# One step's delay for the weights' preparation, and a new order of work, in the first stage of a one-core language-model layer

## The chip, the cores and the metric

One core of a Trainium2 chip runs the whole program. The metric is the device time of one execution in microseconds. A kernel is run several times and the median is taken; one further execution is recorded by the hardware profiler.

## What is computed

One transformer layer on 4 sequences of 1024 token ids. It embeds the tokens, runs a gated linear attention with 12 heads and then a mixture of 15 routed experts and one shared one. The part that matters here is the beginning, cut from the reference:

```python
h = segm_table[segment_label] + pos + token_table[ids]          # 4096 tokens x 192
x_norm = rmsnorm(layernorm(h)) * ln_w
latent = silu(x_norm @ w_comp)                                  # 4096 x 128
params = (latent @ w_reso).reshape(B, L, 12, 4)
gate   = clip(1.2 * sigmoid(amp0 * amp2 * cos(phase1 - phase3) * temperature) - 0.1, 0.05, 0.95)
decay  = clip(0.3 + 0.65 * sigmoid(head_decay), 1e-5, 0.999)
# experts, used much later: fc1_w (16, 192, 384), fc1_b, ln_w, ln_b, fc2_w (16, 384, 192), fc2_b
```

The experts' weights are not used in the first stage. They are only prepared there. fc1 is scaled by 64 and split into a high and a low half in 16 bits. fc2 is scaled by the experts' layer-norm weight, its columns' mean is taken off, and it is split in the same way; the layer-norm bias times fc2 goes into a bias table.

## The kernel before

The program has three stages with barriers between them: `prepare`, `attend`, and the experts. The change lies in `prepare` alone. Each engine runs its own list of instructions in order, written out by hand, and waits on semaphores for the others.

`prepare` has a software pipeline of 11 steps (`STEPS = NG + 3`). Tokens come in 8 groups (`NG`) of 512; the 16 experts come in 8 pairs (`PER = 2`). A call such as `tile(2)` inside step n means group n - 2, and a call such as `centre(n - 1)` means pair n - 1. What each engine does in step n, in its order:

- **GpSimd**: `norm(n)`, six small operations for the two norms' factors; four gathers of group n + 2 from the token table (L387), into one of two buffers; the diagonals of two experts (L397); the low half of fc1 of the first expert of pair n (L406).
- **VectorE**: the position added to the gathered tokens (L759); the second half of xT copied from PSUM (L765); x1 of group n - 1 (L770); h of group n, which needs TensorE's one-hot matmul of the segments (L778); its statistics (L783, L789); `second_lo(n - 2)` (L749); `centre(n - 1)`, which takes off the column means (L733); in step 0 the decays, in step 1 the folding of the attention's weights; the parameters of group n - 3 copied (L799); the low half of the latent of group n - 2 (L808); the low half of fc1 of the second expert of pair n (L741).
- **ScalarE**: the first half of xT (L525); xs of group n - 1 (L532); fc1 of pair n scaled in place (L480); fc2 of pair n scaled (L509); the high half of fc1 (L490); SiLU and the high half of the latent of group n - 2 (L542, L548); `second_hi(n - 1)` (L518). In step 0 also the decays, with three table functions.
- **TensorE**: the one-hot matmul of group n (L616); transposes of xs of group n - 2 (L629); the parameters of group n - 3 (L639); `bias_sums(n + 1)`, in step 0 those of pairs 0 and 1 (L594); the latent of group n - 2 (L651); `column_sums(n)` (L606).
- **SP** issues the loads of the experts' raw weights, pair after pair, into parts of the weights' buffers that are written later. It waits for the first eight gathers ahead of pair 2, and from pair 4 on for the high half of an earlier pair.

`column_sums` of a pair writes the PSUM bank that `centre` of the pair before reads, so it waits:

```python
for e in pair(q):                               # column_sums, L598
    pe.wait_ge(s.w2_scaled, e + 1)
    if q:
        pe.wait_ge(s.centred, PER * q)
```

Behind the pipeline stands the gates' chain for all 4096 tokens at once: tanh (L558), phases (L824 on), sine (L561), products, a second tanh (L563), clipping and the keys' scale (L847). Its `th`, `ph` and `amp` lie in the buffers of the gathered tokens and of xs.

## Time and profile before

| | us |
|---|---|
| median of 3 runs | 1109.83 |
| lowest and highest of them | 1104.68, 1114.73 |
| profiled execution | 1118.31 |
| its span from first to last instruction | 1116.6 |
| first stage in it, up to the last VectorE instruction of the gates | 160.3 |

The span is shorter than the execution by what lies around the first and the last instruction. An engine's busy time in a stretch of the span is the sum of its instructions' times there; with the stretch cut at the beginning of VectorE's steps it shows which engine, if any, fills a step.

### The profile page before, as it was taken

How to read it: one execution, taken by the hardware profiler on the slowest of the kernel's cores; microseconds unless marked ns; L12 is line 12 of the kernel's file. 1: busy time of each engine (PE TensorE's matmuls, PEld its weight loads, DVE VectorE, ACT ScalarE, POOL GpSimd, SP SyncE). 2: the span in 40 equal slices, each digit the busy share in tenths (PEclk: the TensorE clock that was granted, in tenths of full speed). 3: DMA queues.
4: the chain of work that ended last, by engine and by line, in shares of the span. 5: the costliest groups of instructions: out<-in, count | busy, mean ns of one | idle time of the engine just before them, and what ended most of it. 6: DMA issues, size and time to landing. Idle time of an engine off the chain costs nothing. (4 is left out here: it accounts for less than half of the span.)

```text
span 1116.6 us, 29042 instructions
## 1 busy us (share of the span) xinstructions
PE 878.4 (79%) x7781; PEld 631.4 (57%) x7782; DVE 798.6 (72%) x2398; ACT 596.1 (53%) x1348; POOL 697.3 (62%) x960
## 2 busy tenths in 40 slices
PE   3788746888888888758988940589999999999872
PEld 1455534766776667626555530366666666667651
DVE  3677765888888888546877850687887777777983
ACT  1576633444444444356566520367666666667873
POOL 6566425777777777310677674636667667667695
PEclk9676676999999999769999965699999999999997
DMA  7941000000000000010232231423222322333683
GB/s 194 233 126 22 13 1 1 3 0 0 0 0 0 0 0 0 1 43 21 79 123 104 87 131 70 126 57 92 78 84 86 96 83 86 96 88 105 192 245 91
DMA packets 72575, 79.79 MB, mean 71 GB/s; under 512 B 12410, under 2 KB 66006, under 8 KB 72502
## 3 DMA queue, kind: packets, MB, share of 16 engines
q1 hardware_dynamic: 59386, 49.96, 16.3%
q0 software_dynamic: 12256, 28.89, 8.0%
q8 instruction: 33, 0.54, 0.2%
q14 instruction: 40, 0.33, 0.1%
q10 hardware_dynamic: 860, 0.08, 0.1%
HBM read 45.76 MB, written 33.06 MB: 71 GB/s over the span
## 5 line engine op out<-in xcount | busy, mean ns | idle before, releaser
L2007 PE MATMUL bank<-W,hT 128*128 (+1 forms) x1278 | 151.7, 251 | 18.4 <-issue 8.3
L2007 PEld LDWEIGHTS bank<-W,hT 128*128 128x128 f16 x1278 | 107.3, 97 | 73.6 <-issue 40.0
L1994 PE MATMUL bank<-W,exT 128*128 (+3 forms) x710 | 141.9, 331 | 0.6
L946 POOL TENSOR_TENSOR rn<-ms,neghalf 128x24 f32<-128x24 f32 x32 | 133.3, 4167 | 3.4 <-POOL ms L943 1.4
L1920 POOL DMA_INDIRECT y_tok<-y,dest_i x110 | 116.9, 1063 | 21.6 <-issue 21.6
L2256 DVE BATCH_NORM_STATS2 est<-h 128x6 f32<-128x384 f32 x142 | 79.2, 558 | 54.7 <-ACT h L2057 52.1
L1348 POOL DMA_INDIRECT x_rows<-xp,slot_i x96 | 95.7, 997 | 35.1 <-issue 27.6
L2057 ACT ACTIVATE h<-bank 128x384 f32<-128x384 f32 x142 | 69.5, 489 | 66.9 <-PE bank L1994 61.4
L2065 ACT ACTIVATE hT<-bank 128x384 f16<-128x384 f16 x142 | 69.5, 489 | 52.1 <-PE bank L2027 49.3
L1467 PE MATMUL bank<-xnT,w 96*128 96x512 f16 x384 | 87.9, 388 | 2.0 <-ACT xnT L1440 2.0
L1916 POOL TENSOR_TENSOR ers<-eva,neghalf 128x1 f32<-128x1 f32 x142 | 79.9, 563 | 11.8
L1994 PEld LDWEIGHTS bank<-W,exT 128*128 128x128 f16 (+1 forms) x710 | 64.5, 99 | 33.3 <-issue 6.2
L1908 POOL TENSOR_SCALAR eva<-emv 128x1 f32<-128x1 f32 x142 | 29.0, 204 | 84.7 <-DVE emv L2270 51.8
L2258 DVE SCALAR_TENSOR_TENSOR hp<-h,hp 128x384 f16<-128x384 f32 x142 | 80.9, 570 | 0.0
L2060 ACT ACTIVATE hp<-h 128x384 f16<-128x384 f32 x142 | 74.3, 523 | 4.5
L2027 PE MATMUL bank<-ident,hp 128*128 128x128 f16 x852 | 71.4, 220 | 0.0
L1983 PE MATMUL bank<-ident,xin 128*128 128x128 f16 x568 | 56.5, 223 | 15.8 <-DVE exT L2241 8.5
L1122 DVE TENSOR_TENSOR att<-bank,mats 128x384 f32<-128x384 f32 x128 | 65.2, 552 | 2.7 <-PE bank L1028 2.1
L1028 PE MATMUL bank<-qkT 16*128 16x128 f32 x768 | 60.9, 290 | 5.7 <-issue 2.8
L1467 PEld LDWEIGHTS bank<-xnT,w 96*128 96x128 f16 x384 | 38.1, 100 | 46.4 <-issue 3.6
L2241 DVE COPY exT<-bank 128x512 f16<-128x512 f16 x142 | 58.1, 409 | 4.6 <-issue 2.6
L1028 PEld LDWEIGHTS bank<-qkT 16*128 16x128 f32 x768 | 48.8, 188 | 20.1 <-issue 19.0
(329 smaller groups left out, 2097.1 us busy)
## 6 DMA issues: line engine op xcount, KB each, us to landing
xin<-x_rows SPq DMA_DIRECT2D x110, 130.0 KB, 2.1
x1buf<-y_tok SPq DMA_DIRECT2D x32, 288.0 KB, 4.1
x_rows<-xp SPq DMA_DIRECT2D x8, 512.0 KB, 3.1
xin<-x_rows SPq DMA_DIRECT2D x32, 128.0 KB, 2.9
W<-in_L_ffn_fc_w SPq DMA_DIRECT2D x14, 288.0 KB, 5.6
out<-hbuf SPq DMA_DIRECT2D x32, 96.0 KB, 2.8
W<-in_L_ffn_fc_w SPq DMA_DIRECT2D x14, 192.0 KB, 4.7
W<-in_L_ffn_fc_w SPq DMA_DIRECT2D x28, 96.0 KB, 4.9
```

Source lines behind the costliest of these rows:

```text
L946: pool.tensor_tensor(rn[:], ms[:], v.neghalf[:, 0:NQ], ALU.pow).then_inc(s.a_rn, 1)
L1028: mm = pe.matmul((S0, S1)[jj][:, g * P:(g + 1) * P], qkT[r, 1, g * P:(g + 1) * P], qkT[r, 0, g * P:(g + 1) * P], start=True, stop=True)
L1348: pool.indirect_dma_start(v.x_rows, bass.IndirectOffsetOnAxis(ap=slot_i[:, half, b, k:k + 1], axis=0), xp[:, half, b, :], None).then_inc(f ...
L1467: mm = pe.matmul(dst[:], w12[:, a, q, cols], xnT[:, c, q, :], start=(m == 0 and q == 0), stop=(m == 2 and q == 1))
L1916: pool.tensor_tensor(rs[:, k:k + 1], va[:, k:k + 1], v.neghalf[:, 0:1], ALU.pow).then_inc(s.e_rs, 1)
L1920: pool.indirect_dma_start(v.y_tok, bass.IndirectOffsetOnAxis(ap=dest_i[:, k:k + 1], axis=0), y[:, k % 4, :], None).then_inc(e_out[k % 4], 16)
L1994: mm = pe.matmul(HP[m][:, 0:FH], xT[0:rows, m, c, :], w[0:rows, b, :], start=(j == 0), stop=(j == len(PACKED) - 1))
L2007: mm = pe.matmul(YP[m][:, 0:D], hT[:, m, a, c * P:(c + 1) * P], w[:, b, c, :], start=(j == 0 and c == 0), stop=(j == 2 and c == FK - 1))
L2027: mm = pe.transpose(half_bank(dst, FH)[:, c * P:(c + 1) * P], hp[:, m, a, c * P:(c + 1) * P], v.ident16[:])
L2060: act.activation(hp[:, m, 0, :], h[:, m, :], ACT.Copy, scale=HS).then_inc(s.e_hi, 1)
L2256: dve.bn_stats(st[:, m, :], h[:, m, :]).then_inc(s.e_st, 1)
L2258: dve.scalar_tensor_tensor(hp[:, m, 1, :], h[:, m, :], HS, hp[:, m, 0, :], ALU.mult, ALU.subtract).then_inc(s.e_lo, 1)
```

## The change

- Each preparation of the weights is done one step later than before, but for the bias sums' first pair: bias sums of pair n, the high half and the scaling of pair n - 1, column sums of pair n - 2, centring of pair n - 2, `second_hi(n - 2)` and `second_lo(n - 3)` stand in step n.
- TensorE's column sums move from the end of a step to behind the transposes.
- ScalarE's separate scaling pass of fc1 goes; the high half is scaled in its own pass, the low half in VectorE's subtraction. VectorE does the low halves of both experts of a pair, GpSimd none.
- ScalarE copies both halves of xT, VectorE none.
- The decays' chain runs ahead of the pipeline, its scales in step 0; the folding of w_comp moves into step 1, that of the attention's weights into step 2.
- SP loads no expert weight before the first four gathers have landed; w_comp is loaded behind the first pair.
- The gates are formed in two parts, seven groups and one; the first part begins in the last steps.

The core of the diff (semaphores' names, unchanged function bodies that only move and the gates' arithmetic are cut):

```diff
@@ sync
-            sp.dma_start(v.wcomp[:], halves(v.w_comp)).then_inc(s.ld_wc, 16)
             for e in range(E - 2):
                 q = e // PER
+                if e == 0:
+                    sp.wait_ge(s.tok0, NB * 16)
+                if e == PER:
+                    sp.dma_start(v.wcomp[:], halves(v.w_comp)).then_inc(s.ld_wc, 16)
                 if e == 2 * PER:
-                    sp.wait_ge(s.tok0, NB * 16)
                     sp.wait_ge(s.tok1, NB * 16)
@@ gpsimd
-                first_lo(c)
@@ scalar
-            def first_scaled(q):
...
             def first_hi(q):
                 for e in pair(q):
-                    act.wait_ge(s.w1_in, e + 1)
+                    wait_raw(act, e)
                     if q:
-                        act.wait_ge((s.w1_lo, s.w1_lov)[e % PER], q)
+                        act.wait_ge(s.w1_lo, e - PER + 1)
                     for c in range(2):
-                        ins = act.activation(v.W1[:, e, 2 * c, :], raw1(e, c), ACT.Copy)
+                        ins = act.activation(v.W1[:, e, 2 * c, :], raw1(e, c), ACT.Copy, scale=WS)
...
-                    act.activation(xT[:, 0, :], bank[2][0:HD, :], ACT.Copy).then_inc(s.xT_a, 1)
+                    for k in range(2):
+                        ins = act.activation(xT[:, k, :], bank[2 + k][0:HD, :], ACT.Copy)
+                    ins.then_inc(s.xT_a, 1)
+                if n == STEPS - 2:
+                    tanh_of(*parts[0])
...
-                first_scaled(n)
-                second_scaled(n)
-                first_hi(n)
+                first_hi(n - 1)
+                second_scaled(n - 1)
...
-                second_hi(n - 1)
-                if n == 0:
-                    decays()
+                second_hi(n - 2)
...
+            decays()
             pipeline(step)
+            sine(0)
+            tanh_of(*parts[1])
+            sine(1)
+            squash(0)
+            squash(1)
@@ tensor
                     mm.then_inc(s.xT_mm, 1)
+                column_sums(n - 2)
...
-                if n == 0:
-                    bias_sums(0)
-                bias_sums(n + 1)
+                bias_sums(n)
                 if tile(2):
                     i = tile(2)[0]
+                    if i == 0:
+                        pe.wait_ge(s.wc_ok, 1)
...
-                column_sums(n)
@@ vector
             def first_lo(q):
-                for e in pair(q)[1:2]:
+                for e in pair(q):
                     dve.wait_ge(s.w1_hi, e + 1)
                     for c, r in enumerate((slice(0, P), slice(0, HI1))):
-                        ins = dve.tensor_tensor(v.W1[r, e, 2 * c + 1, :], raw1(e, c)[r], v.W1[r, e, 2 * c, :],
-                                                ALU.subtract)
-                    ins.then_inc(s.w1_lov, 1)
+                        ins = dve.scalar_tensor_tensor(v.W1[r, e, 2 * c + 1, :], raw1(e, c)[r], WS,
+                                                       v.W1[r, e, 2 * c, :], ALU.mult, ALU.subtract)
+                    ins.then_inc(s.w1_lo, 1)
...
-                    dve.tensor_copy(xT[:, 1, :], bank[3][0:HD, :]).then_inc(s.xT_v, 1)
...
-                second_lo(n - 2)
-                centre(n - 1)
+                second_lo(n - 3)
+                centre(n - 2)
+                first_lo(n - 1)
                 if n == 0:
-                    decays()
+                    decay_scales()
                 if n == 1:
+                    fold_comp()
+                if n == 2:
                     fold_attention()
+                if n == STEPS - 1:
+                    phase_of(0)
...
-                first_lo(n)
...
+            decays()
             pipeline(step)
+            product_of(0)
+            phase_of(1)
             dve.wait_ge(s.ld_b2, 16)
             dve.wait_ge(s.raw2_read, E)
             dve.tensor_tensor(v.B2[:], bank[7][0:E, 0:D], v.B2[:], ALU.add).then_inc(s.b2_ok, 1)
...
+            product_of(1)
+            gates_of(0)
+            gates_of(1)
```

## Rows read from the trace of the kernel before

**Rows 1.** The page's first line: the whole execution.

```profile
span 1116.6 us, 29042 instructions
```

**Rows 2.** Windows by VectorE step: length; busy PE, PEld, DVE, ACT, POOL; PEclk; DMA.

```profile
66.75:80.65 13.90, 13.90 (x50) 8.62 (x48) 9.89 (x25) 10.12 (x25) 9.00 (x14) 0.65 0.70 185
...
95.80:111.43 15.63, 15.63 (x52) 9.61 (x52) 9.61 (x25) 9.83 (x23) 10.07 (x15) 0.64 0.15 24
111.43:126.59 15.16, 10.88 (x47) 7.64 (x46) 12.63 (x25) 9.82 (x23) 10.51 (x15) 0.81 0.13 24
126.59:142.70 16.11, 14.11 (x47) 9.73 (x46) 10.51 (x25) 9.72 (x23) 5.84 (x8) 0.55 0.00 1
142.70:153.10 10.40, 7.75 (x40) 4.89 (x39) 8.53 (x18) 6.16 (x12) 0.00 (x0) 1.00 0.02 4
153.10:160.30 7.20, 0.00 (x0) 0.00 (x0) 5.00 (x11) 2.62 (x3) 0.00 (x0) 0.62 0.00 0
```

**Rows 3.** Timeline of TensorE around step 6: start, length, instruction, idle before.

```profile
108.33 2.12 PE L606 MATMUL bank<-W,mats 128*128 128x192 f32 x12
110.38 1.55 PE L616 MATMUL bank<-segw,hotT 12*128 12x384 f32 x4
111.86 1.08 PE L629 MATMUL bank<-mats,xs 128*96 128x128 f32 x8
112.78 0.99 PE L639 MATMUL bank<-wreso,latS 128*128 128x48 f32 x8
114.83 2.12 PE L594 MATMUL bank<-late,diag 128*16 128x192 f32 x12 [1.06 <-POOL diag L397]
116.88 1.98 PE L651 MATMUL bank<-xT,wcomp 96*128 96x512 f32 x4
122.08 4.18 PE L606 MATMUL bank<-W,mats 128*128 128x192 f32 x12 [3.22 <-DVE W L733]
```

**Rows 4.** Timeline: VectorE's x1 in steps 5 and 6, and GpSimd's low half.

```profile
101.19 1.24 DVE L770 TENSOR_SCALAR x1buf<-hbuf,mv,rs 128x192 f32<-128x192 f32 x4
...
113.58 3.25 DVE L770 TENSOR_SCALAR x1buf<-hbuf,mv,rs 128x192 f32<-128x192 f32 x4
...
114.95 1.77 POOL L406 TENSOR_TENSOR W<-W 128x384 f16<-128x384 f32 x2
```

**Rows 5.** Timeline of steps 5 and 6: the operations that move or go.

```profile
104.79 1.40 DVE L749 SCALAR_TENSOR_TENSOR W<-W 128x576 f16<-128x576 f32 x2
...
106.10 1.42 DVE L733 SCALAR_TENSOR_TENSOR W<-bank,W 128x576 f32<-128x576 f32 x2
106.79 1.75 ACT L490 ACTIVATE W<-W 128x384 f16<-128x384 f32 x4
...
110.49 1.01 DVE L741 TENSOR_TENSOR W<-W 128x384 f16<-128x384 f32 x2
...
112.97 0.59 ACT L525 ACTIVATE xT<-bank 96x512 f32<-96x512 f32 x1 [1.98 <-PE bank L629]
112.98 0.69 DVE L765 COPY xT<-bank 96x512 f32<-96x512 f32 x1 [0.60 <-PE bank L629]
```

**Rows 6.** Timeline of the start; last, later gathers' time from issue to landing.

```profile
10.23 0.94 POOL L387 DMA_INDIRECT tok<-in_L_tok_token_table,tok_id  x1 [0.30 <-issue]
...
17.40 1.88 DVE L759 TENSOR_TENSOR tok<-tok,pos 128x768 f32<-128x768 f32 x1 [3.10 <-DMA tok<-in_L_tok_token_table,tok_id]
...
24.19 6.34 PE L594 MATMUL bank<-W,diag 128*16 128x192 f32 x24 [11.43 <-DMA W<-in_L_ffn_fc_w]
...
38.22 4.00 PE L594 MATMUL bank<-W,diag 128*16 128x192 f32 x12 [4.06 <-DMA W<-in_L_ffn_fc_w]
...
44.56 0.66 DVE L720 TENSOR_SCALAR latT<-latT,cols 96x192 f32<-96x192 f32 x2
...
46.83 0.96 DVE L724 SCALAR_TENSOR_TENSOR wlat<-latT,wlat 128x768 f16<-128x768 f32 x1
...
DMA to landing us min/median/max: 3.3/3.6/3.8
```

More of the change, by code:

```diff
@@ L291, in raw2 @@
             return a.rearrange("p (k d) -> p k d", k=FK)
+        parts = ((0, NG - 1), (NG - 1, NG))
         th = tok[:].rearrange("p s b d -> p (s b d)").rearrange("p (n k) -> p n k", k=4)
@@ L399, in diagonals @@
                                        ALU.mult).then_inc(s.diag_ok, 1)
-            def first_lo(q):
-                for e in pair(q)[0:1]:
-                    pool.wait_ge(s.w1_hi, e + 1)
-                    for c, r in enumerate((slice(0, P), slice(0, HI1))):
-                        ins = pool.tensor_tensor(v.W1[r, e, 2 * c + 1, :], raw1(e, c)[r], v.W1[r, e, 2 * c, :],
-                                                 ALU.subtract)
-                    ins.then_inc(s.w1_lo, 1)
             def norm(i):
@@ L473, in decays, with first_hi @@
                 act.activation(df, df, ACT.Exp).then_inc(s.df_ok, 1)
-            def first_scaled(q):
+            def first_hi(q):
                 for e in pair(q):
                     wait_raw(act, e)
+                    if q:
+                        act.wait_ge(s.w1_lo, e - PER + 1)
                     for c in range(2):
-                        ins = act.activation(raw1(e, c), raw1(e, c), ACT.Copy, scale=WS)
-                    ins.then_inc(s.w1_in, 1)
-            def first_hi(q):
-                for e in pair(q):
-                    act.wait_ge(s.w1_in, e + 1)
-                    if q:
-                        act.wait_ge((s.w1_lo, s.w1_lov)[e % PER], q)
-                    for c in range(2):
-                        ins = act.activation(v.W1[:, e, 2 * c, :], raw1(e, c), ACT.Copy)
+                        ins = act.activation(v.W1[:, e, 2 * c, :], raw1(e, c), ACT.Copy, scale=WS)
                     ins.then_inc(s.w1_hi, 1)
@@ L692, in _, with fold_comp @@
             link(dve.tensor_scalar(v.fcol[:], bank[3][0:HD, w + 4:w + 6], WS, None, ALU.mult))
-            dve.wait_ge(s.ld_wc, 16)
-            for k in range(2):
-                link(dve.tensor_scalar(v.wcomp[:, k], v.wcomp[:, k], cols[:, 0, k:k + 1], None, ALU.mult))
             dve.sem_inc(s.cols_ok, 1)
+            def fold_comp():
+                dve.wait_ge(s.ld_wc, 16)
+                for k in range(2):
+                    link(dve.tensor_scalar(v.wcomp[:, k], v.wcomp[:, k], cols[:, 0, k:k + 1], None, ALU.mult))
+                dve.sem_inc(s.wc_ok, 1)
             def decays():
@@ L736, in first_lo @@
             def first_lo(q):
-                for e in pair(q)[1:2]:
+                for e in pair(q):
                     dve.wait_ge(s.w1_hi, e + 1)
                     for c, r in enumerate((slice(0, P), slice(0, HI1))):
-                        ins = dve.tensor_tensor(v.W1[r, e, 2 * c + 1, :], raw1(e, c)[r], v.W1[r, e, 2 * c, :],
-                                                ALU.subtract)
-                    ins.then_inc(s.w1_lov, 1)
+                        ins = dve.scalar_tensor_tensor(v.W1[r, e, 2 * c + 1, :], raw1(e, c)[r], WS,
+                                                       v.W1[r, e, 2 * c, :], ALU.mult, ALU.subtract)
+                    ins.then_inc(s.w1_lo, 1)
             def second_lo(q):
@@ L816, in step, with span_of, phase_of, product_of @@
                     ins.then_inc(s.b1_lo, 1)
+            def span_of(k):
+                return slice(parts[k][0] * G * H, parts[k][1] * G * H)
+            def phase_of(k):
+                c = span_of(k)
+                dve.wait_ge(s.g_tanh, k + 1)
+                dve.wait_ge(s.xT_mm, done(NG - 1))
+                dve.tensor_tensor(ph[:, c], th[:, c, 1], th[:, c, 3], ALU.subtract).then_inc(s.g_phase, 1)
+                link(dve.tensor_scalar(amp[:, c], th[:, c, 2], 1.0, None, ALU.add))
+                link(dve.scalar_tensor_tensor(amp[:, c], th[:, c, 0], 1.0, amp[:, c], ALU.add, ALU.mult))
+            def product_of(k):
+                c = span_of(k)
+                dve.wait_ge(s.g_sin, k + 1)
+                link(dve.tensor_tensor(ph[:, c], ph[:, c], ph[:, c], ALU.mult))
+                link(dve.tensor_scalar(ph[:, c], ph[:, c], -0.25, 0.125, ALU.mult, ALU.add))
+                dve.tensor_tensor(amp[:, c], amp[:, c], ph[:, c], ALU.mult).then_inc(s.g_prod, 1)
+            def gates_of(k):
+                c = span_of(k)
+                lo, hi = parts[k]
+                places = v.gates[:, lo * G:hi * G]
+                dve.wait_ge(s.g_sig, k + 1)
+                link(dve.tensor_scalar(amp[:, c], amp[:, c], 0.6 / WS, 0.5 / WS, ALU.mult, ALU.add))
+                link(dve.tensor_scalar(places.rearrange("p t h -> p (t h)"), amp[:, c], 0.05 / WS, 0.95 / WS,
+                                       ALU.max, ALU.min))
+                by_place = places.rearrange("p (c b) h -> p c b h", b=NB)
+                key_scale = v.scale[:, lo:hi, H:].rearrange("p c (o h) -> p c o h", o=1).broadcast_to(
+                    [P, hi - lo, NB, H])
+                link(dve.tensor_tensor(by_place, by_place, key_scale, ALU.mult))
+            decays()
             pipeline(step)
+            product_of(0)
+            phase_of(1)
             dve.wait_ge(s.ld_b2, 16)
```

72 lines of the change are left out of this document (25 added, 47 removed).

## The prediction

> **What bounds the kernel now.** I read the busy time by step first. The change touches only the first stage, which ends at 160.3 us of 1116.6 [rows 1, 2]; everything behind it I take as unmoved, since the attention stage starts behind a barrier with the same data. VectorE's step 3 begins at 66.75, steps 5 to 7 at 95.80, 111.43 and 126.59, and step 7 ends at 142.70: 76.0 us for five steps, 15.2 each, while no engine but TensorE has more than 12.6 us of work in one [rows 2]. So the steps wait for each other. TensorE's timeline of step 6 shows how [rows 3]. Column sums (2.12), one-hot matmuls (1.55) and transposes (1.08) follow each other; then VectorE copies xT (0.69), makes x1 (1.24), the sums h, the statistics, the low halves of the second weights (1.40) and centres the previous pair (1.42) [rows 4, 5]; and only then may TensorE start the next column sums, at 122.08, after 3.22 us of nothing. That ring closes once per step, 108.33 to 122.08. It costs twice: TensorE's granted clock drops to its low level after the gap, and the same twelve column sums then take 4.18 instead of 2.12 [rows 3]. A step that begins so has TensorE busy from end to end, or nearly, at a mean clock of 0.55 to 0.64 (steps 5 and 7) [rows 2]. Steps alternate: one with a gap at the high level, one without a gap at the low one, and both last about 15 us. On top of that, GpSimd's low half (1.77) stretched VectorE's x1 from 1.24 to 3.25 in step 6 [rows 4], which is why VectorE's work is 12.63 there and 9.61 in step 5 [rows 2].
>
> **The ring is opened.** Column sums of pair n-2 now stand behind the transposes of step n, and centring of that pair in VectorE's same step. Column sums wait for the centring of the pair before, which was in the step before. From one column sum to the next the only ring left is column sums plus centring, 2.1 + 1.4 us. The other ring (transposes of group i, column sums, parameter matmuls, bias sums, latent matmul, SiLU, the latent's two halves, x1 of group i+2, xs, its transposes) has 8.3 us on TensorE [rows 3] and an estimated 6 on the others, but it spans two steps, so 7 each. Neither binds; the busiest engine does.
>
> **Work of each engine per step, after.** VectorE: step 5 is the clean one, 9.61 [rows 2]; less the xT copy 0.69, plus the other half of the low halves 1.01 [rows 5], is 9.93. The new form multiplies in the same instruction; L749 has that form at 1.40 for two of 576 columns, so 0.47 for 384, against 0.50 for the plain subtraction [rows 5]: no extra cost, bounds -0.1 to +0.3 per step. ScalarE: 9.83 less the scaling pass 1.75 (as long as the L490 pass, same shape) plus the second xT copy 0.59 [rows 2, 5] is 8.7. GpSimd: 10.07 less 1.77 [rows 2, 4] is 8.3, with the issue gaps between its instructions about 9.9. TensorE at the high level: 2.12 + 1.55 + 1.08 + 0.99 + 2.12 + 1.98 = 9.84 [rows 3]. All four lie within 1.3 us. VectorE or TensorE sets the step at 10 us if nothing waits; four engines so close together will hand over with some waits, so I take 10.8, with bounds 10.0 and 13. Step 4 has the biases' low half on top (0.6). Five steps: 5 x 10.8 + 0.6 = 54.6 for 76.0, **-21.4**; by the bounds -25 to -10.
>
> What hides the moved work: the scale inside ScalarE's first pass is free because the pass is there anyway. The xT copy that goes to ScalarE (0.59) stands in front of xs, which waits for VectorE's x1 (0.95 + 1.24 into its step), so it is covered while ScalarE's 8.7 stays under the step; uncovered it is 0.6 per step. GpSimd's low half ends its stretching of x1, which is in the ring today in the steps that have it.
>
> **Start.** Today gathers and weight loads run together: the fourth gather is issued at 10.23 and VectorE's first step waits until 17.40 [rows 6]. SP now holds all weights until those four gathers have landed. Later gathers, beside little traffic, land 3.6 us after issue [rows 6]: 10.23 + 3.6 = 13.8, so the first step begins 3.6 us earlier (bounds 0 and 4.5). Queued behind SP's new wait are all weight loads, then wcomp, which goes behind the first pair; TensorE waits for the first pair in its bias sums, with every later one-hot matmul queued behind that wait, and for wcomp only in step 2, when it has long landed. TensorE's first bias sums wait for their load until 24.19 today [rows 6]; by then the queues had carried eight gathers and much of the second pair too, all of which must be carried after as well but no longer ahead of the first pair. I put the first pair at 23 (bounds 21.5, and 27.8 if its load came 3.6 later than today). Then, in TensorE's order: twelve bias sums, half of the 6.34 [rows 6], at 26.2; one-hot matmuls at 27.8; VectorE's h, statistics, low halves and wcomp's scaling, some 5 us, to 33; step 2 with 9.9 of work and the attention weights' folding, 44.56 to 47.79 or 3.2 [rows 6], to 46.2. The third pair, landed at 38.22 today, still lands in time for that (its bias sums, 3.2, and the latent matmul, 2.0, would end at 43.4). Today step 0 also holds the bias sums of two pairs and the first column sums, and step 1 of TensorE has its own wait for a load; these waits stay in the queue but no longer have the ring behind them. So step 3 begins at 46.5 instead of 66.75, **-20.3**; bounds 45 and 52. The decays' chain (small operations handed between ScalarE and VectorE) runs in the wait before the gathers, where VectorE has nothing else, today 3.10 us of recorded wait [rows 6]; uncovered it would delay the first step by at most about that much.
>
> **End.** The drain gets longer. Today 17.6 us lie between step 7 and the stage's end: 10.4 of three drain steps and 7.2 of gates [rows 2]. After, one more step's weight work falls into the drain: VectorE 1.40 + 1.42 + 2.0 = 4.8 [rows 5]. ScalarE has to do about as much, side by side, and its first tanh now waits for the parameters of group 6 with the last SiLU queued behind it (1.3). Of the gates' 7.2, seven eighths of the tanh and of the phases are moved up beside the drain, but the small second parts come back as short instructions, of which the fixed cost stays; I take these two as even. **+6.1**, bounds +2 (the gates' early part gains) and +11 (a full step more).
>
> **Sum.** -21.4 - 20.3 + 6.1 = -35.6: the first stage ends at 124.7, the profiled span goes from 1116.6 to 1081. The profiled run took 1118.31 with what lies around the span, 8.5 above the median of 1109.83 and 3.6 above the slowest timed run; I subtract from the median: **1074**. The bounds of the terms reach from -45 to -16, which all at once are unlikely: 1066 to 1084 for this case alone.
>
> **Rivals.** First, hand-offs take the place of the ring: four engines within 1.3 us of each other never line up, or the clock falls in every second step, and a step lasts 13. Five steps cost 11 more: -24.6, **1085**. For it: step 7, which has no GpSimd stretch of x1, still has 10.51 of VectorE work [rows 2], so operations do lengthen beside each other. Against it: no chain that I can add up gives 13.
>
> Second, the clock. In step 6 TensorE ran one-hot matmuls, transposes and parameter matmuls and then stood still for 1.06 us, without a fall: the bias sums after that took 2.12, the high-level figure [rows 3]. It fell after 3.22 us of nothing. In the new order the idle rest of a step is about 1 us, so the high level should hold. If it falls in every step all the same, a step costs what step 5 did, 15.4 with TensorE busy throughout [rows 2], and only start and end differ: 5 x 15.4 + 0.6 = 77.6, total -12.6, **1097**. The Trainium skill, page "TensorE: Matmul & The Clock Gate", section "Part 4: PE-mode transpose", speaks for this rival: it says that a transpose doesn't count as busy for the clock, and the new order sets the one-hot matmuls and transposes right behind the latent matmul. By that rule the time would be this rival's; step 6 does not bear it out.
>
> Third, slower than before: TensorE stays at the low level through the whole stage. The ratio is 4.18 to 2.12, so a step is 9.84 x 1.9 = 18.7. It has its place in the start: TensorE waits there for each of the first three pairs, and with everything else faster it would go into step 3 at the low level and be the bound itself. 5 x 18.7 + 0.6 = 94.1, which is 39.5 over the forecast; step 2 and the drain at the low level cost some 9 more: +13, **1123**. It decides from 16.1 us per step on. Against it: each dense run of bias sums and latent matmuls ended at the high level today, as before 108.33 [rows 3].
>
> **How the numbers follow.** Forecast 0.60, hand-offs 0.20, clock in every step (or a loop that stays at 15 for another reason) 0.13, low level throughout 0.07. Runs of this kernel differ by up to 0.5% from their median, so 1%, 11 us, is about what tells from no change: below 1099 is faster. The forecast, the first rival and over half of the second lie there: 0.88; the rest of the second and some of the third within 1%: 0.06; slower 0.06. The range holds the forecast and the first rival with its upper side: 1066 to 1094.
>
> **What would show it.** Right: the stage ends near 125; VectorE's steps are 10 to 11.5 us long from step 3 on with hardly a wait; the granted clock is 1.00 from about 40 us to the drain; x1 is at 1.2 to 1.3 in every step; the first position add starts near 14. Wrong: column sums that still wait for centring or ScalarE; 12 column sums at 4.2 in steps 3 to 7; VectorE waiting for the latent's high half; bias sums waiting for a load beyond step 2; a drain over 28 us.

## The result and the profile after

The changed kernel takes 1082.99 us (median of 4 runs, 1082.17 to 1083.29) beside 1108.65 for the kernel before (median of 4, 1104.68 to 1114.73): a ratio of 0.9729, with a 95% interval of 0.9687 to 0.977. It is faster by 2.7%. The prediction was 1074, with a range of 1066 to 1094.

The profiled execution took 1083.29. Its page begins:

```profile
span 1081.6 us, 29016 instructions
```

That is 35.0 less than the span of before [rows 1]. The windows by VectorE step (steps 3 to 7, then drain and gates; columns as in [rows 2]) show where it went:

```profile
50.88:60.77 9.89, 9.89 (x54) 6.81 (x53) 9.79 (x26) 8.71 (x22) 7.58 (x11) 1.00 0.81 188
60.77:71.41 10.64, 10.64 (x61) 7.44 (x60) 10.47 (x28) 9.21 (x22) 9.02 (x13) 1.00 0.74 205
71.41:81.43 10.02, 8.90 (x44) 5.47 (x42) 9.92 (x25) 8.47 (x20) 8.66 (x11) 1.00 0.25 42
81.43:91.49 10.06, 9.71 (x51) 6.14 (x50) 9.96 (x26) 7.73 (x19) 8.60 (x11) 1.00 0.22 39
91.49:101.90 10.41, 8.35 (x50) 5.96 (x49) 9.84 (x27) 7.68 (x20) 6.85 (x11) 1.00 0.00 0
101.90:113.30 11.40, 9.18 (x39) 6.43 (x38) 9.64 (x20) 9.79 (x23) 0.00 (x0) 0.85 0.02 4
113.30:124.82 11.52, 1.60 (x10) 0.97 (x8) 8.48 (x24) 5.47 (x10) 0.00 (x0) 0.73 0.00 1
```

Read the length against the third busy figure, VectorE's. In [rows 2] a step of 14 to 16 us held 9.6 to 12.6 us of VectorE's work; now a step of 9.9 to 10.6 holds 9.8 to 10.5. VectorE is the bound of these five steps: the one wait of it that the timeline records in them is 0.47, in step 7. TensorE is as full in steps 3 and 4 (9.89 and 10.64), but it is catching up there: its one-hot matmuls begin at 56.76, 66.00 and 75.23, 9.2 apart, and in step 5 it waits for VectorE (at 78.91 below). The granted clock is 1.00 in all five. Five steps take 51.0 for 76.0, -24.9 by the unrounded starts. Step 3 begins at 50.88 instead of 66.75, -15.9. From the end of step 7 to the stage's end are 22.9 us instead of 17.6, +5.3. The sum is -35.5 (160.30 to 124.82). The rest of the span is 956.8, against 956.3 before: nothing behind the first stage moved.

TensorE's timeline, first in the start and then in step 6:

```profile
24.26 4.00 PE L595 MATMUL bank<-W,diag 128*16 128x192 f32 x12 [11.50 <-DMA W<-in_L_ffn_fc_w]
28.18 2.92 PE L617 MATMUL bank<-segw,hotT 12*128 12x384 f32 x4
31.04 4.02 PE L595 MATMUL bank<-W,diag 128*16 128x192 f32 x12
...
39.58 4.05 PE L607 MATMUL bank<-W,mats 128*128 128x192 f32 x12
43.56 2.12 PE L595 MATMUL bank<-W,diag 128*16 128x192 f32 x12
...
78.91 2.19 PE L607 MATMUL bank<-W,mats 128*128 128x192 f32 x12 [1.11 <-DVE W L735]
...
84.10 1.98 PE L649 MATMUL bank<-xT,wcomp 96*128 96x512 f32 x4
86.02 1.55 PE L617 MATMUL bank<-segw,hotT 12*128 12x384 f32 x4
87.50 1.08 PE L627 MATMUL bank<-mats,xs 128*96 128x128 f32 x8
88.78 2.19 PE L607 MATMUL bank<-W,mats 128*128 128x192 f32 x12 [0.20 <-DVE W L735]
```

The last row answers to the last of [rows 3]. There the column sums waited 3.22 for centring and then took 4.18; here they wait 0.20 and take 2.19. The first rows show that the start is not so clean: bias sums, one-hot matmuls and column sums take 4.0, 2.9 and 4.05 there, about twice what they take later, so TensorE is at its low level from 24.26 until the bias sums at 43.56. Here the durations have to tell the level: the trace's records of the granted clock begin only at 43.59, and the windows give 1.00 for a stretch without a record.

VectorE's timeline, with what it waited for in brackets:

```profile
14.11 0.96 DVE L761 TENSOR_TENSOR tok<-tok,pos 128x768 f32<-128x768 f32 x1 [2.40 <-DMA tok<-in_L_tok_token_table,tok_id]
...
31.22 1.02 DVE L775 TENSOR_TENSOR hbuf<-tok,bank 128x384 f32<-128x384 f32 x2 [7.95 <-PE bank L617]
...
43.66 1.42 DVE L735 SCALAR_TENSOR_TENSOR W<-bank,W 128x576 f32<-128x576 f32 x2 [2.81 <-PE bank L607]
...
82.30 1.23 DVE L767 TENSOR_SCALAR x1buf<-hbuf,mv,rs 128x192 f32<-128x192 f32 x4
...
109.69 0.69 DVE L810 TENSOR_TENSOR latT<-latS,latT 128x512 f16<-128x512 f32 x1 [1.76 <-ACT latT L534]
...
115.92 0.69 DVE L810 TENSOR_TENSOR latT<-latS,latT 128x512 f16<-128x512 f32 x1 [2.60 <-ACT latT L534]
```

Two waits in the start cost 10.8 us, both for TensorE (7.95 and 2.81); the drain has waits of 1.8 and 2.6 for ScalarE's high half of the latent. x1 takes 1.23; it took 3.25 in [rows 4].

### The profile page after: what moved, and what is told of

It reads as the page before. It is cut to its first block and busy times, and to the rows that moved or that the text cites. A ratio compares the mean times of both kernels' runs of the same rounds, so it can differ in the third digit from the quotient of the medians.

```text
span 1081.6 us, 29016 instructions
## 1 busy us (share of the span) xinstructions
PE 858.3 (79%) x7781; PEld 619.3 (57%) x7782; DVE 791.1 (73%) x2415; ACT 586.2 (54%) x1327; POOL 688.9 (64%) x944
## 5 line engine op out<-in xcount | busy, mean ns | idle before, releaser
L1995 PE MATMUL bank<-ident,xin 128*128 128x128 f16 x568 | 56.3, 223 | 15.4 <-DVE exT L2253 7.6
```

The costliest lines, as they stand in the source:

```text
L1995: mm = pe.transpose(half_bank(XT, META)[:, c * P:(c + 1) * P], xin[:, k, c * P:(c + 1) * P], v.ident16[:])
```

## The experiments

All were compared with runs of the kernel before on the same chip. In the first group these had a median of 1113.29, in the second of 1115.14, in the third of 1115.02, so times of different groups compare best by their ratios. Stage ends and step times are of one profiled execution each.

**Column sums behind the transposes, alone.** The kernel before, with this edit:

```diff
                     mm.then_inc(s.xT_mm, 1)
+                column_sums(n - 1)
...
-                column_sums(n)
...
-                    dve.wait_ge(s.col_sum, e + 1)
+                    dve.wait_ge(s.col_sum, PER * (q + 1))
```

The last two lines let the centring of a pair wait for the sums of both its experts, as in the changed kernel.

> The kernel before with one edit: the column sums of pair n-1 stand behind the transposes instead of those of pair n at the step's end; all else as before. Theory (the ring column sums, h, statistics, centring sets the steps before): the ring is gone, and the next one shows. By the rows of before that is VectorE with ScalarE: x1, xs (2.0), ScalarE's three passes over the weights (5.7), SiLU and the latent's high half (1.3), VectorE's latent low half (0.7), low half of fc1 (1.0), position add and xT (1.6), then the next x1: 12.3 per step, up to 13.5 where GpSimd stretches x1. Steps 3 to 7 then take 62 to 67 us instead of 76, the whole 1095 to 1100. Rival (the gain of the change comes from the moved and dropped passes, not from the ring): steps stay at 15, no change, 1106 to 1110.

Measured: 1104.12 (1102.73 to 1111.53), ratio 0.9914 [0.9887, 0.994]; the profiled execution was the slowest of them. Its five steps take 65.7, its stage ends at 150.84. The view of waits for steps 3 to 7 (who waited, for whom; us in all, times, longest):

```profile
DVE latT L807 <- ACT latT L548: 12.2, 5, 3.7
...
PE bank L594 <- POOL diag L397: 6.8, 3, 3.5
```

The ring that the prediction described is open, and two other waits are in its place: VectorE for the latent's high half, which stands on ScalarE behind the passes over the weights, and the bias sums for diagonals, which stand on GpSimd behind the low half. Column sums still wait twice for a late centring, 4.6 us in all (8.8 in the five steps of before). The five steps are as long as the theory said; its 1095 to 1100 is missed by 4 us. Opening one ring gives about 1%.

**Loads not held back.** The changed kernel, with the first pair's loads issued at once:

```diff
-                if e == 0:
-                    sp.wait_ge(s.tok0, NB * 16)
...
                 if e == 2 * PER:
+                    sp.wait_ge(s.tok0, NB * 16)
```

> The changed kernel with one part undone: SP waits for the first gathers ahead of pair 2 as before, not ahead of the first load. Theory (the first pair landed at 24.2 in both kernels, and TensorE's first bias sums with all one-hot matmuls behind them wait for that): the first position add falls back from 14.1 to about 17.4, nothing else moves, the whole 1081 to 1085. Rival (the prediction's: a first step that begins 3.6 us earlier is worth that): 1086 to 1088.

Measured: 1084.62 (1079.29 to 1086.52), ratio 0.9752 [0.9703, 0.9801], not told apart from the changed kernel. The first position add begins at 17.63 again instead of 14.11, but TensorE's first bias sums begin when they did with the loads held:

```profile
24.45 3.90 PE L594 MATMUL bank<-W,diag 128*16 128x192 f32 x12 [11.69 <-DMA W<-in_L_ffn_fc_w]
28.27 1.55 PE L616 MATMUL bank<-segw,hotT 12*128 12x384 f32 x4
```

The first pair is there at 24.45 here and at 24.26 with the loads held; the three us that the gathers gain are spent in the wait for that pair. The time lies in the theory's range. Not all else stayed in place: in this execution the level rose behind the first bias sums, and step 3 began at 48.81 instead of 50.88.

**The low half of a pair's first expert back on GpSimd.** The changed kernel, with a plain subtraction there (shortened; the waits for it on SP and ScalarE follow):

```diff
+                for e in pair(q)[0:1]:
+                    pool.wait_ge(s.w1_hi, e + 1)
+                    for c, r in enumerate((slice(0, P), slice(0, HI1))):
+                        ins = pool.tensor_tensor(v.W1[r, e, 2 * c + 1, :], raw1(e, c)[r], v.W1[r, e, 2 * c, :], ALU.subtract)
+                    ins.then_inc(s.w1_lop, 1)
...
-                for e in pair(q):
+                for e in pair(q)[1:2]:
                     dve.wait_ge(s.w1_hi, e + 1)
```

> The changed kernel with GpSimd doing the low half of the first expert of each pair again (as a plain subtraction, so that this half lacks the factor 64), VectorE only the other. Theory: GpSimd's step goes from 9.9 to 11.7 with its gaps and VectorE's x1 or first low half is stretched again by about 1.8 in some steps, so steps of 11 to 12 instead of 10.2: the whole 1087 to 1095. Rival (GpSimd is off the path and VectorE, freed of 1.0 per step, sets the step): 1078 to 1082.

Measured: 1095.93 (1095.43 to 1099.1), ratio 0.9855 [0.9805, 0.9906]; stage end 136.8. VectorE has less to do and the steps take 58.1 instead of 51.0. From the waits of steps 3 to 7, and the timelines of VectorE and GpSimd:

```profile
ACT W L486 <- POOL W L409: 12.1, 4, 4.2
```
```profile
93.46 3.34 DVE L765 SCALAR_TENSOR_TENSOR W<-W 128x576 f16<-128x576 f32 x2
...
93.74 1.78 POOL L409 TENSOR_TENSOR W<-W 128x384 f16<-128x384 f32 x2
```

Two prices show. ScalarE's next high half waits for GpSimd's low half, 12.1 us in all. And VectorE's second low half, 1.39 in the changed kernel's step 6, takes 3.34 beside it: the stretch of x1 in [rows 4], on another operation. The Trainium skill, page "SBUF — State Buffer", section "SBUF: two separate sides", names a port pair that VectorE and GpSimd share and hold for a whole instruction; these rows agree: 1.39 + 1.78 is 3.17, and 3.34 was measured. Having both halves on VectorE is worth 12 us of the stage.

**TensorE busy before the first bias sums.** The changed kernel with 14 matmuls that nothing reads:

```diff
+                if n == 0:
+                    for _ in range(14):
+                        pe.matmul(bank[2][:, 0:3 * P], v.ones, v.mats[:, 0:3, :].rearrange("p a n -> p (a n)"),
+                                  start=True, stop=True)
                 bias_sums(n)
```

> The changed kernel with 14 matmuls of 384 columns on constants, into a PSUM bank not yet in use, ahead of the first bias sums, where TensorE stands still for 11.5 us. Theory (the start came out 4.4 us longer than predicted because TensorE begins it at its low level: bias sums 4.00, one-hot 2.92, again 4.02 and 2.92, column sums 4.05): at the high level from 24.3 on this chain is up to 7 us shorter, step 3 begins at 45 to 48 instead of 50.9, the whole 1077 to 1081. Rival (the landing of pairs 0 to 2 sets the start): step 3 still begins at 50 to 51, 1082 to 1084.

Measured: 1082.38 (1079.56 to 1083.98), ratio 0.9721 [0.967, 0.9772]; step 3 at 50.47 for 50.88.

```profile
25.75 2.11 PE L595 MATMUL bank<-W,diag 128*16 128x192 f32 x12 [0.63 <-DMA W<-in_L_ffn_fc_w]
...
31.58 3.10 PE L595 MATMUL bank<-W,diag 128*16 128x192 f32 x12 [2.24 <-DMA W<-in_L_ffn_fc_w]
...
39.20 3.88 PE L607 MATMUL bank<-W,mats 128*128 128x192 f32 x12
```

The first bias sums run at the high level, TensorE then waits 2.24 for the second pair, and the level falls again. What the clock gives is taken back by that wait and that fall; the rival's numbers hold.

**Column sums at the end of the step again, everything else as changed.**

```diff
                     mm.then_inc(s.xT_mm, 1)
-                column_sums(n - 2)
...
                     mm.then_inc(s.lat_mm, 1)
+                column_sums(n - 2)
```

> The changed kernel with the column sums of pair n-2 put back to the end of TensorE's step n, behind the latent matmuls, everything else as changed. Theory A (the one-step delay is what opened the ring, the place inside the step matters little: VectorE, busy 9.9 us of each 10.2 us step, stays the bound because the sums of step n only have to be done when VectorE comes to its centring 3.6 us into the step): steps 3 to 7 stay at 10.0 to 10.8 us, time within 3 us of the changed kernel, 1082 to 1086. Theory B (the place is what matters: the sums now follow the latent, which follows ScalarE's xT copy and the 2.1 us bias sums, so centring waits for them and the second low half and the next step move out): steps of 12 to 13 us with VectorE waiting on the sums' bank, +10 us or more, 1092 to 1100.

Measured: 1112.52 (1104.89 to 1114.3), ratio 0.9977 [0.9949, 1.0005]. Theory A fell. Theory B's +10 or more holds, its 1092 to 1100 doesn't: with this one line back in its old place the change gives nothing that can be measured. A step, on VectorE and on TensorE:

```profile
89.84 1.42 DVE L735 SCALAR_TENSOR_TENSOR W<-bank,W 128x576 f32<-128x576 f32 x2 [3.13 <-PE bank L607]
91.18 1.95 DVE L743 SCALAR_TENSOR_TENSOR W<-W 128x384 f16<-128x384 f32 x4
93.06 0.34 DVE L801 COPY params<-bank 128x192 f32<-128x192 f32 x1
```
```profile
93.54 1.92 PE L637 MATMUL bank<-wreso,latS 128*128 128x48 f32 x8 [1.24 <-DVE params L801]
95.39 4.02 PE L595 MATMUL bank<-W,diag 128*16 128x192 f32 x12
99.34 2.29 PE L648 MATMUL bank<-xT,wcomp 96*128 96x512 f32 x4
101.47 2.12 PE L607 MATMUL bank<-W,mats 128*128 128x192 f32 x12
```

Follow the times: column sums, centring, first low half, copy of the parameters, the next parameters' matmuls (they need the bank that the copy frees), bias sums, latent, column sums. That is a ring of 1.42 + 1.95 + 0.34 + 1.92 + 4.02 + 2.29 + 2.12 = 14.06, and from step 4 on the steps are 13.1 to 14.9. It is another ring than that of [rows 3], and it was not in the prediction. Against the changed kernel the stage loses 5.1 in the start, 14.4 in five steps (65.4) and 10.8 in the drain.

**The gates in one part, behind the last step.** The changed kernel, with

```diff
-        parts = ((0, NG - 1), (NG - 1, NG))
+        parts = ((0, NG),)
```

and the second part's calls and the early tanh and phases left out.

> The changed kernel with the gates formed in one part behind the last step instead of in two. Theory A (the prediction's: forming them in two parts is about even, as the first part's work lies beside waits but each operation is paid twice): stage end within 3 us of 124.8, time 1081 to 1086. Rival (the first part hides real work): stage end 128 to 131, time 1086 to 1090. Other rival (the second set of short operations costs more than it hides): stage end 121 to 123, 1079 to 1081.

Measured: 1085.46 (1079.94 to 1085.68), ratio 0.9734 [0.969, 0.9779]. From the end of step 7 to the end of the stage the profiled execution, the fastest of the five, has 22.9 us (101.72 to 124.59), like the changed kernel's 22.9. In these two executions the two parts are even.

Up to the end of step 7 this run has the changed kernel's instructions, so it is a second execution of its start and of its steps. TensorE in the start and in step 3, and the window of step 6:

```profile
31.07 2.11 PE L591 MATMUL bank<-W,diag 128*16 128x192 f32 x12 [0.82 <-DMA W<-in_L_ffn_fc_w]
...
56.21 3.87 PE L603 MATMUL bank<-W,mats 128*128 128x192 f32 x12 [1.19 <-DVE W L731]
```
```profile
81.46:91.58 10.12, 8.01 (x30) 5.22 (x29) 10.02 (x26) 8.08 (x20) 8.84 (x10) 0.78 0.20 39
```

The level rose 14 us earlier than in the changed kernel's execution, behind the first bias sums, and step 3 began at 48.68 instead of 50.88. It fell again behind gaps in steps 3 and 6, at a mean clock of 0.88 and 0.78, and these steps still took 10.05 and 10.12.

**Bias sums one step later, behind the transposes.** The changed kernel with the loads at once, and

```diff
+                bias_sums(n - 1)
                 column_sums(n - 2)
...
-                bias_sums(n)
...
-                diagonals(c + 2)
+                diagonals(c + 1)
```

> The changed kernel with the bias sums one step later too, behind the transposes and ahead of the column sums (GpSimd's diagonals one step later to match), and the loads of the first pair not held back. Theory (in the start, steps 1 and 2 are set by the one-hot matmuls that stand behind the bias sums of the pair that lands last: 7.95 us of VectorE's wait in step 1): step 2 of VectorE begins at 27 to 31 instead of 36.3, step 3 at 44 to 48 instead of 50.9, time 1077 to 1081. Rival (the landing of pairs 1 and 2, at about 31 and 39 us, and the column sums behind them still set step 3): step 3 at 49 to 51, time 1081 to 1084. Second rival (in the later steps bias sums, now ahead of the column sums, delay centring): steps 3 to 7 lengthen by 0.5 to 1 us each, time 1083 to 1088.

Measured: 1080.36 (1078.17 to 1082.4), ratio 0.9686 [0.964, 0.9732]. Step 3 begins at 47.06, 3.8 earlier, but five steps take 53.2: the bias sums now wait for diagonals up to 2.21, and x1 once 0.95 for GpSimd. The time lies in the theory's range, but step 2 begins at 35.09 and not at 27 to 31, after 2.00 of waiting for its gathers, and the second rival took back over half of what the start gave. Of the 3.8 only a part can be the edit's: runs with the changed kernel's bias sums began step 3 at 48.68 and 48.81.

**Bias sums one step later, in their old place.** As above, but behind the parameters' matmuls:

```diff
-                bias_sums(n)
+                bias_sums(n - 1)
...
-                diagonals(c + 2)
+                diagonals(c + 1)
```

> The changed kernel with the loads of the first pair not held back and the bias sums one step later but in their old place behind the parameters' matmuls (diagonals one step later to match). Theory (the start is shortened as in the run with the bias sums behind the transposes, without their waits for GpSimd's diagonals of 0.7 and 2.2 us ahead of the column sums): step 3 begins at 45 to 48 instead of 50.9, steps 3 to 7 take 50 to 52, time 1076 to 1080. Rival (the scaling pass of a pair now waits for the bias sums of the same step, at the end of TensorE's step, and ScalarE becomes late): steps of 11 us and more, time 1083 to 1092.

Measured: 1081.99 (1079.53 to 1084.08), ratio 0.9699 [0.9669, 0.9728]. Step 3 at 48.25, five steps 52.5, drain 22.9. The theory's 45 to 48, 50 to 52 and 1076 to 1080 are each missed by a little, the rival's steps of 11 us and more did not come. Neither variant is told apart from the changed kernel.

**Sums at the end, with the parameters' copy moved.** The kernel with the sums last, and on VectorE

```diff
+                if tile(3):
+                    i = tile(3)[0]
+                    dve.wait_ge(s.par_mm, done(i))
+                    dve.tensor_copy(...).then_inc(s.par_ok, 1)
                 second_lo(n - 3)
                 centre(n - 2)
...
-                if tile(3):
...
```

> The changed kernel with the column sums at the end of TensorE's step (the run that lost all of the gain: steps of 13.8 us), and VectorE's copy of the parameters moved from behind the first low half to ahead of the second low half. Theory (a second ring closed there: column sums 2.12, centring 1.42, first low half 1.95, copy of the parameters 0.34, parameters' matmuls 1.91, bias sums 4.02, latent 2.29, column sums again, 14 with hand-offs; the copy and not the place of the sums ties TensorE's next step to centring): steps 3 to 7 go back to 10 to 11.2 us, the parameters' matmuls wait no more, bias sums take 2.12, time 1082 to 1089. Rival (the place of the sums alone makes VectorE wait for them in each step, copy or no copy): steps of 12 to 14 us with VectorE's centring waiting 2 us or more, time 1095 to 1113.

Measured: 1098.52 (1096.38 to 1099.88), ratio 0.984 [0.9802, 0.9878]. In steps 3 to 7 the theory of the ring holds: 52.5 instead of 65.4 (9.9, 11.3, 10.1, 10.1, 11.2), though the sums still stand at the end. The bias sums took 2.12 in two of the steps and about 3.7 in two others. The total misses it by 10 us, because the theory forgot the start (step 3 at 56.03, 5.2 later than with the sums behind the transposes) and the drain (32.0 instead of 22.9). VectorE in the drain:

```profile
116.91 1.42 DVE L735 SCALAR_TENSOR_TENSOR W<-bank,W 128x576 f32<-128x576 f32 x2 [5.57 <-PE bank L607]
...
130.28 1.42 DVE L735 SCALAR_TENSOR_TENSOR late<-bank,late 128x576 f32<-128x576 f32 x2 [7.01 <-PE bank L607]
```

Column sums at the end stand behind the latent matmul, which waits for ScalarE's copy of xT. With no other work left, that queue shows in full.

**Sums at the end, with TensorE's gap filled.** The kernel with the sums last, and

```diff
                     pe.wait_ge(s.lat_ok, done(i))
+                    if tile(0):
+                        for _ in range(14):
+                            pe.matmul(bank[4][:, 0:D], v.ones, v.mats[:, 0:2, :].rearrange("p a n -> p (a n)")[:, 0:D],
+                                      start=True, stop=True)
                     pe.wait_ge(s.par_ok, prev(i))
```

> The same kernel with the column sums at the end of the step, the copy left where it was, and 14 matmuls of 192 columns that nothing reads put on TensorE into the 3 to 4 us in which it waits for that copy (steps 3 to 7). Theory (the low clock after the gap is a price of its own in the ring: bias sums 4.02 for 2.12, parameters 1.91 for 0.99): with the gap filled the bias sums take 2.12 and the step goes from 13.8 to 11 to 12 us, time 1099 to 1105. Rival (the ring's length is waits and hand-offs, and the filler only delays the parameters' matmuls): steps stay at 13.5 to 14.5, time 1110 to 1116.

Measured: 1111.83 (1110.96 to 1113.85), ratio 0.9979 [0.9955, 1.0003]. TensorE in one step:

```profile
91.75 4.72 PE L637 MATMUL bank<-mats 128*128 128x192 f32 x28
96.30 0.99 PE L641 MATMUL bank<-wreso,latS 128*128 128x48 f32 x8
97.22 2.12 PE L595 MATMUL bank<-W,diag 128*16 128x192 f32 x12
```

The filler was sized wrong. Fourteen of these fp32 matmuls leave 28 records and take 4.72 us. The gap was no 3 to 4 us either: in the run with the sums last it is nothing, 3.83 and three times about 1.24 in TensorE's steps 3 to 7. So the parameters' matmuls, free from the end of the copy at 93.01, now wait for the filler, and the time, though it lies in the rival's range, decides nothing. The rows still show the price of the low level in that ring: bias sums 2.12 for 4.02, parameters 0.99 for 1.92, 2.8 us a step. A filler of the right length was not tried.

**Without the delay of one step.** The changed kernel, with

```diff
-                first_hi(n - 1)
-                second_scaled(n - 1)
+                first_hi(n)
+                second_scaled(n)
```

and likewise the other steps of the preparation (second_hi, column_sums, centre, first_lo, second_lo), each one step earlier.

> The changed kernel without the delay of one step: the preparation of pair n runs in step n again on ScalarE and VectorE (high half, scaling pass, first low half; column sums and centring of pair n-1, second low half of pair n-2), all else as changed: column sums behind the transposes, low halves on VectorE, ScalarE's single pass. Theory (the delay takes a wait away: without it ScalarE's scaling pass of pair n waits in the middle of its step for the bias sums of the same step, and its latent copies and high halves stand behind it): steps 3 to 7 of 11.5 to 13 us with ScalarE waiting 2 to 4 us in each, the drain 2 to 4 us shorter, time 1086 to 1096. Rival (place and passes opened the rings, the delay is worth nothing in a step and costs one at the end): steps of 10 to 10.8, stage end 116 to 122, time 1074 to 1081.

Measured: 1082.63 (1081.77 to 1083.12), ratio 0.9701 [0.9664, 0.9738]: the same as the changed kernel. The theory fell, but the rival's time was missed too. Steps take 51.0; the start is 2.5 later (53.42) and the drain 4.4 shorter (18.5), so the stage ends at 122.93, 1.9 earlier. The wait that I expected for the pair's bias sums does not exist, since TensorE runs ahead of VectorE: for the pair that VectorE's step 3 (from 53.42) works on, the bias sums begin at 52.61, and ScalarE's scaling pass comes at 57.83 without a wait:

```profile
52.61 2.12 PE L595 MATMUL bank<-W,diag 128*16 128x192 f32 x12
```
```profile
57.83 2.17 ACT L492 ACTIVATE W<-W,lnT 128x192 f32<-128x192 f32 x6
```

**The kernel before, once more**, for the spread of its runs:

> The kernel before, once more with a profile. Theory (the spread of its runs, 1104 to 1118, lies in its first stage, where waits and the TensorE clock set the step, and not in the rest of the kernel): the stage ends 1 to 10 us earlier than the 160.30 us of the first profile if the run is faster than 1118, and the rest of the span stays 956 +- 2 us. Rival (the spread lies in the later stages): the stage ends at 159 to 161 and the rest is shorter by the difference.

Measured: 1114.57. The windows of its steps 3 to 5:

```profile
63.82:77.72 13.90, 9.90 (x45) 7.22 (x44) 11.26 (x25) 10.12 (x25) 9.00 (x14) 0.84 0.76 194
77.72:94.81 17.09, 16.39 (x61) 9.97 (x61) 10.43 (x27) 9.91 (x24) 10.35 (x15) 0.73 0.15 28
94.81:108.50 13.69, 10.39 (x44) 5.92 (x41) 11.71 (x24) 9.82 (x23) 9.37 (x14) 0.88 0.16 24
```

The stage ends at 155.62 instead of 160.30, the rest of the span is 957.3 against 956.3: the theory holds for this pair of executions. The same kernel had other steps and other clocks in [rows 2]. Its runs follow the clock: in one group 1107.84 at a mean of 0.917 and 1119.22 at 0.902.

What the parts do together, by stage end (of one profiled execution, for the sums moved alone 7 us slower than the median) and median time:

| kernel | column sums | preparation | low halves, scaling | stage end | us |
|---|---|---|---|---|---|
| before | end of step | at once | split, extra pass | 155.6, 160.3 | 1109 to 1115 |
| sums moved alone | behind transposes | at once | split, extra pass | 150.8 | 1104 |
| all but the place of the sums | end of step | delayed | VectorE, one pass | 155.2 | 1113 |
| the same, parameters' copy moved | end of step | delayed | VectorE, one pass | 140.5 | 1099 |
| all but the delay | behind transposes | at once | VectorE, one pass | 122.9 | 1083 |
| changed | behind transposes | delayed | VectorE, one pass | 124.8 | 1083 |

## Why the prediction was right, and where it was off

**The bound.** "The steps wait for each other" was right. The ring was one of several: with it open, the parameters' bank, the diagonals and the latent's high half each held a step in one of the runs. The gain of 26 us needs the place of the column sums and the rest of the change together: the place alone gives about 9 (ratio 0.9914), the rest alone nothing measurable (0.9977). In the steps the place matters because of what stands behind the centring: with the parameters' copy moved ahead, sums at the end cost 1.5 us in five steps, 5.2 in the start and 9.1 in the drain. Of the rest, GpSimd's low half (12 us of the stage), the loads, the gates and the delay were undone one by one; ScalarE's single pass, the copies of xT and the new place of the decays were not, so what each of these gives is not shown. The prediction told the opened ring with the delay in it (sums of pair n-2 in step n); it opens for pair n-1 as well, and the delay is no part of the gain.

**Steps, -21.4 forecast, -24.9 measured.** VectorE was to have 9.93 us in a step and has 9.8 to 10.5. The 0.8 us that I added for hand-offs are 0.1 to 0.6. The work of the others came out as summed: ScalarE 7.7 to 9.2 for 8.7, GpSimd 6.9 to 9.0 for 8.3; TensorE's six groups at step 6 as in [rows 3]. One reading was short: of the 3.0 us by which VectorE's step 6 exceeded step 5, x1 is 2.0; the rest is the low halves of fc1 (1.73 for 1.01) and of the latent (1.00 for 0.69), beside GpSimd's next low half, which ran from 123.56.

**Start, -20.3 forecast, -15.9 measured.** Three sizes were off: the first pair landed at 24.26 and not at 23, its bias sums took 4.00 and not 3.2, the one-hot matmuls behind them 2.92 and not 1.55. The 3.2 was half of 6.34 for 24 bias sums, but these were no equal halves: in the trace of before the first twelve fill 24.19 to 28.20, at the low level, and the rest runs at the high one. So the sums h of step 1 came at 31.2 instead of 27.8; the column sums at 4.05 added 2.81 of waiting. Holding the loads did not bring the first pair earlier (24.45 without it), and raising the clock before it uncovered the second pair's landing. The level itself is worth about 2 us of the 4.4 by which the start missed: with an early rise step 3 began at 48.68 (gates in one part, one execution each). The decays cost nothing, as forecast: they end at 11.7, ahead of the first add at 14.11 (13.8 forecast).

Where the 15.9 come from is only in part shown: undone alone, the place of the sums takes back 5.1 and the delay 2.5. A row of before points to a part that the prediction did not price and no run undoes, the decays in step 0:

```profile
31.20 1.61 DVE L700 TENSOR_SCALAR dec<-dec 128x12 f32<-128x12 f32 x1 [9.35 <-ACT dec L469]
```

VectorE waited 9.35 for them there, behind ScalarE's passes over the first pair, and came to step 1 at 38.78; in the changed kernel it does at 21.15.

**End, +6.1 forecast, +5.3 measured.** Without the delay the drain is 4.4 shorter; that is the step of weight work that I put into it at 4.8 or more. The gates in two parts are even in the two executions profiled, as taken.

**The sum and the step that was off.** The terms were to give -35.6 and gave -35.5. That they meet so well is luck: misses of -3.5 in the steps, +4.4 in the start and -0.8 at the end cancel. (The bounds of the terms add up to -45 and -14, not -16.) From the profiled 1118.31 the sum leads to 1082.7; 1083.29 was measured. The miss of 9 us is the step "I subtract from the median". The profiled execution of before had lost 8.5 us more than the median run, and the sum, read from it, held gains that the median run did not have to give. The repeat speaks for this: it was 3.7 us faster than that execution, and its stage ended 4.7 earlier, in the stretch that the change shortens. No execution near the median of 1109.83 was profiled, so that all of the 8.5 lie in the stage is not shown; the rest of the span, the same code in all fourteen profiled executions, took 953.5 to 959.0. The four runs of the changed kernel lie within 1.1 us, but runs with its steps spread further: 5.7 us with the gates in one part, 7.2 with the loads at once.

**The rivals.** Hand-offs at 13 a step: its 1085 is nearer to the measured time than the forecast's 1074, but by luck, for the steps are 10.2; steps of 9.8 to 14.3 are what one low half on GpSimd makes of it. The clock in every step: one-hot matmuls and transposes stand behind the latent in every step, and the clock stayed at 1.00 in all five. That does not bear out the rule for which the prediction names the Trainium skill's page "TensorE: Matmul & The Clock Gate", section "Part 4: PE-mode transpose". The order alone does not bring the level down; where it fell there was a gap as well. The price of this rival was off too: it took a step at the low level for 15.4 us, but in the run with the gates in one part steps in which the level fell took 10.05 and 10.12, as TensorE, 9.2 a step at the high level, has time to catch up. TensorE low throughout: it was low from 24.26 to 43.56 and then rose. The argument against this rival, dense runs of bias sums and latent matmuls that end at the high level, did not carry over to the start: two runs of bias sums (4.00 and 4.02) with one-hot matmuls between them went by at the low level.

## What to carry to other kernels

Where no engine's work at the full clock fills a step, look for the closed chains that cross steps and write down all of them, not the first one found: opening one only shows the next, and two edits that each give 1% or nothing can give 2.7% together. Two things decided here which chains close: where an instruction stands in its engine's queue, and what else stands between it and the instruction that frees its operand's buffer; a delay by one iteration is no substitute when the engine in question already runs ahead. If a sum is read from one profiled execution, subtract it from that execution's time; where the lost time that it removes varies between runs, the median run has less of it to give.

## What was unexpected in the hardware

Whether TensorE's level falls in a gap depended on more than the gap. The same column sums, behind one-hot matmuls and transposes, took 2.19 after 1.11 us of nothing in the changed kernel's step 5 and 3.87 after 1.19 in step 3 of the run with the gates in one part and after 1.12 in the run without the delay. In the repeat of the kernel before, column sums followed bias sums and latent after 1.90 us of nothing and took 2.19, the high figure; in the run with the sums last, parameters' matmuls after one-hot matmuls, transposes and 1.24 us of nothing took 1.91 for 0.99, and the windows show the granted level change behind that gap:

```profile
78.40:79.64 1.24, 0.00 (x0) 0.03 (x1) 1.24 (x4) 1.08 (x2) 0.94 (x2) 0.95 0.36 64
79.64:81.49 1.85, 1.84 (x9) 1.76 (x9) 1.79 (x4) 0.00 (x0) 1.52 (x3) 0.50 0.43 74
81.49:85.44 3.95, 3.95 (x13) 1.63 (x12) 3.85 (x16) 3.25 (x9) 0.71 (x2) 0.50 0.21 36
```

The rise is as uneven: after a first run of bias sums of 3.90 us the one-hot matmuls went at the high level (1.55, loads at once), after one of 4.00 at the low (2.92, changed kernel), and there it stayed for 15 us more of unbroken work. What decides it no run here shows.
